# Issuing the broadcast row of ranks three groups ahead and first in the sync engine's turn

**Profiler page.** One profiled execution on the slowest core, in us unless ns is written; L12 is line 12 of the kernel. 1 busy time (PEld: TensorE's weight loads), 2 busy tenths in 40 slices (PEclk: granted clock), 3 DMA queues, 4 the chain that ended last, 5 costly groups with the idle time before them and its releaser, 6 DMA issues. The chain is left out here.

```text
span 7058.2 us, 100657 instructions
## 1 busy us (share of the span) xinstructions
PE 4367.5 (62%) x25901; PEld 3913.4 (55%) x25901; DVE 5261.5 (75%) x9430; ACT 3157.8 (45%) x5509; POOL 4812.4 (68%) x5080
## 2 busy tenths in 40 slices
PE   2665656467777747777755666654666664666663
PEld 1555656456666636666644555553555553555553
DVE  5766667658888848888865666655888885888887
ACT  1666666444444414444423444433555552555552
POOL 4766666347777757777757777766777774777774
PEclk6666666688898868888877777776777776777876
DMA  2777777449999949999956888864666663666663
GB/s 73 197 196 195 197 201 205 122 136 296 299 292 298 294 125 294 299 296 297 293 166 207 244 244 244 243 201 121 198 197 197 198 199 89 197 197 198 199 197 105
DMA packets 1275821, 1491.03 MB, mean 211 GB/s; under 512 B 395524, under 2 KB 967587, under 8 KB 1275252
## 3 DMA queue, kind: packets, MB, share of 16 engines
q1 hardware_dynamic: 1075428, 991.23, 44.8%
q0 software_dynamic: 199824, 493.36, 25.2%
HBM read 1065.64 MB, written 418.20 MB: 210 GB/s over the span
## 5 line engine op out<-in xcount | busy, mean ns | idle before, releaser
L760 POOL DMA_INDIRECT s_rows<-kv_tab,src_col x2346 | 2218.7, 946 | 733.9 <-issue 688.3
L905 PE MATMUL bank<-s_msg,s_hot 128*128 128x144 f32 (+1 forms) x9408 | 1770.3, 344 | 299.5 <-ACT s_part L800 280.9
L760 POOL DMA_INDIRECT s_rows<-xl_tab,src_col x1564 | 1476.3, 944 | 489.4 <-issue 443.5
L880 PE MATMUL bank<-s_qwin,s_hot_t 128*128 128x128 f32 (+1 forms) x9408 | 1608.7, 326 | 289.8 <-DVE s_prod L1020 156.1
L905 PEld LDWEIGHTS bank<-s_msg,s_hot 128*128 128x128 f32 x9408 | 1565.5, 239 | 352.6 <-ACT s_part L800 308.4
L880 PEld LDWEIGHTS bank<-s_qwin,s_hot_t 128*128 128x128 f32 x9408 | 1513.2, 245 | 312.0 <-issue 182.8
L800 ACT ACTIVATE s_part<-bank 128x288 f32<-128x288 f32 (+1 forms) x2352 | 914.6, 402 | 809.2 <-PE bank L905 762.8
L783 ACT ACTIVATE s_gap<-s_ranks,minus_id 128x1024 bf16<-128x1024 bf16 x588 | 673.1, 1145 | 982.4 <-DMA s_ranks<-rank_tab 980.5
L760 POOL DMA_INDIRECT s_rows<-gat_tab,src_col x782 | 739.8, 946 | 390.4 <-issue 236.3
L895 PE MATMUL bank<-ident,s_alpha 128*32 128x128 f32 (+1 forms) x588 | 185.2, 315 | 1002.3 <-DVE s_msg L1057 850.9
L794 ACT ACTIVATE s_prob<-s_diff 32x128 f32<-32x128 f32 (+1 forms) x588 | 180.5, 307 | 1233.1 <-DVE s_diff L969 1184.2
(11 more groups left out here) (301 smaller groups left out, 4771.3 us busy)
## 6 DMA issues: line engine op xcount, KB each, us to landing
s_qwin<-q_tab SPq DMA_DIRECT2D x3920, 64.0 KB
part_tab<-s_part SPq DMA_DIRECT2D x294, 576.0 KB
part_tab<-s_part SPq DMA_DIRECT2D x294, 544.0 KB
s_ranks<-rank_tab SPq DMA_DIRECT2D x588, 256.0 KB
s_attr_t<-attr_tab SPq DMA_DIRECT2D x196, 512.0 KB
attr_tab<-s_attr_t SPq DMA_DIRECT2D x98, 512.0 KB, 5.5
s_rows<-kv_tab,src_col POOLq DMA_INDIRECT x2346
s_rows<-xl_tab,src_col POOLq DMA_INDIRECT x1564
```

The source lines that it names most:

```text
L760: pool.indirect_dma_start(out=rows[u][:, t, :], out_offset=None, in_=tab, in_offset=bass.IndirectOffsetOnAxis(ap=pl.src_col[:, i * G + t:i ...
L880: ins = pe.matmul(q_ps[h][:, (t - h * per) * QW:(t - h * per + 1) * QW], hot_t[u % 2][:, t * P:(t + 1) * P], qwin[u][:, t, :], start=True, ...
L905: ins = pe.matmul(part_ps[c % 2][:, t * W:(t + 1) * W], hot[u][:, PAIR * c + t, :], msg[u % 2][:, PAIR * c + t, :], start=True, stop=True)
```

**Timings so far.**

| what | value |
|---|---|
| median of 3 runs | 7056.64 us (7054.48 to 7057.89) |
| the profiled execution: its own time, its span | 7060.29 us, 7058.2 us |
| busy: VectorE (DVE), GpSimd (POOL), TensorE (PE), ScalarE (ACT) | 75%, 68%, 62%, 45% of the span |
| loads of `ranks`, in all six passes | 588, 256 KB each |
| ScalarE idle until a load of `ranks` landed | 980.5 us in 332 waits |
| GpSimd's gathers: busy, idle ahead of them for "issue" | 0.95 us each, about 0.30 us each |

**Reference program.**

```python
e = leaky_relu(el[src] + er[dst], 0.01)      # gat; tconv and mha: q[dst] . k[src]; gatv2: att . leaky_relu(xl[src] + xr[dst])
m = segment_max(e, dst)
ee = exp(e - m[dst])
s = segment_sum(ee, dst)
alpha = ee / s[dst]
h = segment_sum(alpha * z[src], dst)         # z: the values of the source nodes
```

**Modification.** The load of `ranks` leaves the function `load` and gets one of its own. In each turn of the sync engine it is issued first, for the group three ahead; the query rows, marks and attributes are still issued for the group two ahead. Ahead of the loop the ranks of groups 0, 1 and 2 are issued before any query rows. It still waits for `gap_done` of the group four before the one it loads. Bytes and number of loads are the same, and so is the work of the other engines.

```diff
--- before.py
+++ after.py
@@ -692,14 +692,16 @@
                         sp.dma_start(qwin[u][:, t, :], q_tab[bass.ds(first, P), :]).then_inc(q_loaded[u], 16)
                     if n >= S:
                         wait(sp, max_done, i - S + 1)
+                    marks = pl.neg_tab[bass.ds(i * G, G), :].unsqueeze(1)
+                    sp.dma_start(neg[u][:, :], bc(marks, [G, H, 2 * P])).then_inc(neg_loaded[u], 16)
+                    if kind == "tconv":
+                        sp.dma_start(attr_t[u][:, :], pl.attr_tab[bass.ds(i * P, P), :]).then_inc(attr_loaded[u], 16)
+
+                def load_ranks(i, k, u, n):
                     if n >= S:
                         wait(sp, gap_done, i - S + 1)
                     sp.dma_start(ranks[u][:, :], pl.rank_tab[i * G:(i + 1) * G, :].rearrange("t e -> (t e)").partition_broadcast(P)
                                  ).then_inc(ranks_loaded[u], 16)
-                    marks = pl.neg_tab[bass.ds(i * G, G), :].unsqueeze(1)
-                    sp.dma_start(neg[u][:, :], bc(marks, [G, H, 2 * P])).then_inc(neg_loaded[u], 16)
-                    if kind == "tconv":
-                        sp.dma_start(attr_t[u][:, :], pl.attr_tab[bass.ds(i * P, P), :]).then_inc(attr_loaded[u], 16)
 
                 def load_messages(i, k, u, n):
                     if n >= S:
@@ -730,6 +732,8 @@
 
                 def body(*g):
                     n = g[3]
+                    if has(n, 3):
+                        load_ranks(*near(*g, 3))
                     if has(n, 2):
                         load(*near(*g, 2))
                     if kind == "gat" and has(n):
@@ -739,6 +743,8 @@
                     if has(n, -2):
                         store_parts(*near(*g, -2))
 
+                for n in range(3):
+                    load_ranks(n, 0, n, n)
                 load(0, 0, 0, 0)
                 load(1, 0, 1, 1)
                 bodies(sp, body)
```

**Forecast.** ScalarE's wait for ranks was taken to bound "gat", GpSimd's gathers the other passes. At most 189 us saved in "gat", less some 20 us kept back, gave about 170 us: 6888 us, range 6855 to 6965 us.

**Outcome.** The edit saved 2.2% of the run time.

The changed kernel took 6901.65 us (median of 4 runs, 6901.09 to 6903.3). Beside it the kernel before took 7055.56 us (median of 4). The ratio is 0.9779, with a 95% interval of 0.9764 to 0.9793: faster by 2.2%, about 154 us. The profiled span fell from 7058.2 to 6899.8 us, by 158.4 us.

The account below looks back on a forecast made before the run.

Parts of the forecast that it names:

- The five passes that were to bring nothing: In "mha", "tconv" and "gatv2", GpSimd sets the pace at 10.0 us per eight gathers; removing ScalarE's rank wait saves nothing.
- What would take over in "gat": In "gat", without the rank wait, GpSimd sets the pace at 16 x 1.25 = 20.0 us a pair of groups.
- The size of the cap: In "gat", the saving is at most 23.86 - 20.0 = 3.86 us a pair over 49 pairs, 189 us.
- About 20 us were kept back: Some 20 us taken off the saving for waits remaining between ScalarE, TensorE and VectorE.
- the starts of passes: The starts of the six passes may give or take a few us.
- the 170 us forecast: Expected saving of the whole change, from "gat": about 170 us.
- The loop without the wait: In "gat", a pair of groups falls from 23.7 to about 17.3 us without the 6.4 us rank wait.
- The way to the other side: Ranks delay query rows about a microsecond a group, "gat" finds another wait: about 7090 us; slower by over 0.2%, chance 0.03.

**Why the prediction was right.**

**The main cause.** In the "gat" pass, and there alone, ScalarE's wait for the row of ranks set the pace: it held back the sines and, behind them in program order, the exponentials that VectorE's messages need. The timeline of the kernel before shows it in one turn: VectorE had written the input of the exponentials by 597.53 us, ScalarE waited for ranks until 600.33 us, and the exponentials began at 607.65 us, 10.1 us after their input was there.

```profile
597.25 0.28 DVE L969 TENSOR_TENSOR s_diff<-bank,s_seg_max 64x128 f32<-64x128 f32 x1
...
607.65 0.31 ACT L794 ACTIVATE s_prob<-s_diff 64x128 f32<-64x128 f32 x1
```

Issued earlier, the ranks have landed when ScalarE comes to them. The gathers of "gat" then span 977.3 us in place of 1124.9 us, and the stretch from the last of them to the next pass 11.8 us less; the profiled span fell by 158.4 us in all. With the ranks early in "gat" alone the kernel was 2.1% faster (ratio 0.9786), within the interval of the whole change (0.9779, 0.9764 to 0.9793), although ScalarE still waited 687.2 us for ranks in the other five passes.

**Why the ranks were late.** The wait fed itself, through the sync engine. In each turn of "gat" it stores a block of edge attributes that ScalarE has copied, and only then comes to the query rows and ranks of its next turn. With ScalarE late, it stood ahead of this store; the first line is from the kernel before, the second from the one after, both from 200 to 1050 us.

```profile
SPq L729 <- ACT s_attr_t L826: 201.9, 46, 6.5
```

```profile
SPq L731 <- ACT s_attr_t L832: 13.9, 8, 3.3
```

So ranks were issued late because ScalarE was late, and ScalarE was late because of the ranks; issuing them earlier breaks the circle. This is read from the traces; no run moves the store alone.

**The five passes that were to bring nothing.** The prediction held them to be paced by GpSimd, one gather each 1.25 us. That was right: from the first gather of the first "tconv" to the last of "mha" the time changed by 0.7 us of 3203.7, and over both "gatv2" by 0.7 us of 2086.5. ScalarE's wait for ranks there turned into a wait for VectorE's `s_diff`, which rose over the whole kernel from 1184.2 to 1799.7 us.

**What would take over in "gat".** GpSimd, the prediction said, at 10.0 us a group of eight gathers. That was right: after the change "gat" issues a gather each 1.25 us with 0.3 us gaps at most, and VectorE waits 135.8 us (of 850) for gathered rows where it had waited for probabilities. With a quarter of the gathers of "gat" left out, the changed kernel took 6862.57 us, some 33 us less than its time with all of them, scaled to that chip: the gathers, their issue or their traffic, did hold the pass.

**The size of the cap.** The prediction took 11.93 us a group from a stretch of 180 to 1330 us and put the most that could be saved at 189 us. But the last gather of "gat" started at 1282.0 us; the last 48 us of that stretch held none. From the first of its 782 gathers to the last the pass ran at 1124.9 / 781 x 8 = 11.52 us a group, and what this term gave was 147.6 us and not 189 us. About 20 us were kept back for waits between the other engines; none of that was needed inside "gat", where the gathers' pace was reached. And the prediction gave a few us to the starts of passes and nothing to their ends, where the end of "gat" brought 11.8 us: before the change the last messages start 28.7 us after the last gather (1310.7 against 1282.0 us), and after it 15.8 us (1151.1 against 1135.3 us). The errors went opposite ways: that the 170 us forecast came near the 154 us measured is in part luck.

**The loop without the wait.** The prediction subtracted the 6.4 us seen in one pair of groups from that pair's 23.7 us and had 17.3 us. That pair was a bad one to take. Over 200 to 1200 us the 42 waits averaged 205.5 / 42 = 4.9 us, and a pair over the pass 23.0 us, which would leave 18.1 us. With only six gathers a group, so that the gathers need 15.0 us a pair, the pass took 22.3 us a pair with the late ranks and 19.0 us with the early ones. So the next limit, waits among VectorE, TensorE and ScalarE, lies about 1 us under GpSimd's 20 us, and not 2.7 us, as far as one execution with a quarter less gathered data can tell. The sum didn't feel this, since GpSimd's 20 us came first.

**Which part of the change did it.** The prediction didn't part the lead (a group earlier) from the place (first in the sync engine's turn). Three groups ahead but still behind the query loads, the gathers of "gat" spanned 978.4 us and the kernel's ratio was 0.9787. First in the turn but only two groups ahead, they spanned 983.6 us, with 34.4 us of waits for ranks left in 850 us, and the ratio was 0.9806 (0.9789 to 0.9822). The lead alone is enough and the place alone nearly, since both bring the load forward by more than most waits lasted: the place by about 6 us in the trace of before, the lead by a whole turn.

**The way to the other side.** Query rows delayed by the ranks in front of them were to cost about a microsecond a group. No pass shows it: every one runs at 10.0 us a group. With six gathers a group TensorE does wait 69.8 us for query rows in 850 us, so that limit is not far below.

The Trainium skill, "Perfetto Trace Analysis", section "Identifying the Most-Contended Engine", names the engine with the highest occupancy as the one to work on. Here the measurement differs: VectorE was the busiest at 75% and GpSimd stood at 68%, yet GpSimd paced five passes: the 0.3 us ahead of each gather doesn't count as busy, and shares over the whole span mix the passes. Reading one pass alone doesn't mend it: in the first "tconv" (1540 to 2440 us) VectorE was busy 769.78 us of 900 and GpSimd 680.63 us. The section "Optimization Strategy" of the same page says that a kernel can have regimes and that gaps are to be read within one; the trace agrees, with 1.44 us a gather in "gat" and 1.25 us elsewhere.

What stays open: whether the gathers' issue or their traffic holds the pair at 20 us in "gat". Their steady 1.25 us in passes that move 198 to 295 GB/s speaks for the issue, but that was argued, not tried.

**What to carry to other kernels.**

A wait counts only in the stage where the engine behind it is what everything else waits for: of 980.5 us of waiting for ranks, 721.1 us lay in passes paced by another engine; all but 111.8 us of these went, and the passes got no shorter. Find the pace of each stage from the first and last start of an operation that happens a fixed number of times, not from a window drawn by eye, and cap the gain by the next pace, here 1.25 us a gather. A small load that an in-order engine needs first is cheap to move: one turn of lead was enough, and a place ahead of the bulk loads nearly so. Ask too what the engine that issues the load was waiting for: here, for the one that the load kept waiting.

**What the runs showed of the hardware.**

A gather of 128 rows took GpSimd the same time at each of the three row lengths here: 944 ns for rows of 144 and of 128 floats, 946 ns for rows of 256, with about 0.30 us ahead of each.
